# Two attention layers on one core: weight pieces ahead of second products in each slot of TensorE's order

## The chip, the cores and the metric

The kernel runs on one core of one Trainium2 chip. The metric is the device time of one execution in microseconds, the median of several runs. Before the change it was 2770.5 us (3 runs, 2767.24 to 2772.18).

## The reference

Two attention blocks run one after the other on x of shape (8, 512, 32, 32), that is 8 batches of 512 channels by 1024 positions, in float32. Layer 0 has 8 heads of 64 channels, layer 1 has one head of 512.

```python
# layer 0
xn = group_norm(x, norm_w, norm_b)                       # 32 groups, eps 1e-5
qkv = einsum('oc,bchw->bohw', qkv_w, xn) + qkv_b         # 8 heads, ch = 64
w = softmax(einsum('bct,bcs->bts', q * scale, k * scale), axis=-1)
a = einsum('bts,bcs->bct', w, v)
x = x + (einsum('oc,bchw->bohw', proj_w, a) + proj_b)
# layer 1
hn = group_norm(x, gn_gamma, gn_beta)                    # eps 1e-6
q, k, v = conv1x1(hn, q_w, q_b), conv1x1(hn, k_w, k_b), conv1x1(hn, v_w, v_b)
attn = softmax(einsum('bci,bcj->bij', q, k) * c ** -0.5, axis=-1)
x = x + conv1x1(einsum('bcj,bij->bci', v, attn), proj_w, proj_b)
```

## The kernel before

Every matrix product is made of float16 pairs: each operand is a hi and a lo part, and three matmuls (hi hi, hi lo, lo hi) stand for one. For layer 1 the weights are multiplied together beforehand, so that a batch needs G (the merged query and key weights times the normalised x, called z1; G and z1 give the scores) and U (z1 times value and projection in one).

**Periods and slots.** The program is a list of periods b = -1 to 8 of 72 slots each (`ALL_SLOTS`, line 101). In period b layer 0 of batch b and layer 1 of batch b-1 are worked on together. A slot holds one unit: 128 rows of scores by 1024 columns, of layer 0 for 64 slots and of layer 1 at slots 30, 35, ... 65 (`L1_AT`, line 66). The scores of two layer-0 units (two heads) are made together in the slot of the first of the two. A unit's way: scores on TensorE; row maximum (line 1033) and bias (line 1038) on VectorE; exponential on ScalarE (line 894); hi part on ScalarE (line 908); lo part on GpSimd (line 1353) or, for units whose probabilities are normalised early (layer 1 and layer-0 units 12 to 43), on VectorE (line 1055); a transposing DMA from SP's queue three slots after the unit's slot; the second product five slots after the unit's slot.

**Pieces.** After the scores of its slot, TensorE does the pieces of the slot, in the order of `PIECES_AT` (line 204). A piece fills one of the two PSUM banks called `work`. There are second products (`pv0` of layer 0, one for four units, 48 matmuls of 256 columns and for some 8 small ones that spread the inverse sums, line 721; `pv1` of layer 1, 96 matmuls of 128 columns), pieces on weights (`qkv`, `g`, `u`, `proj`; 12 matmuls of 512 columns, or 48 of 128), and the small sums of the group norm (`gn`). Which slot has which piece is set by tables written out by hand (lines 74 to 80). In periods 1 to 6 a second product and a weight piece share the slots 0, 8, 12, 16, 20, 24, 28, 32 and 67; slots 0 and 67 have a `pv0` and a `pv1` beside the weight piece. In slots 37, 42, 47, 52, 57 and 62 there are second products alone.

**Banks.** A piece's bank is its number in the whole list modulo 2, so that it waits for the evacuation of the piece two before it, whichever that is:

```python
def bank(piece):
    return work[:, PIECE_NO[piece] % 2, :]
...
before = PIECES[PIECE_NO[piece] - 2]
if before in STAGE_NO:
    pe.wait_ge(staged, STAGE_NO[before] + 1)
elif before in RESID_NO:
    pe.wait_ge(resid_done, RESID_NO[before] + 1)
...
else:
    pe.wait_ge(evacuated, EVAC_NO[before] + 1)
```

`staged` is ScalarE's copy of a q, k, v, G or U piece (lines 925, 927), after which ScalarE makes its hi part (930) and GpSimd, one slot later, its lo part (1358). `resid_done` is VectorE's sum of a projection piece and x (line 1115), made one slot later than the piece's slot, after ScalarE scaled it (935). `evacuated` is VectorE's evacuation of a second product (`pv0`: lines 1081, 1084, 1087, or 1072 and 1076; `pv1`: 1095, 1099). GpSimd makes the lo part of an evacuated raw `pv0` (1364).

**The engines' own orders.** Each engine runs through the same list of slots. VectorE in a slot: row maximum and bias of the slot's unit; residual sums of the pieces of the slot before; conversions of z (1137); inverse sums; lo split of the unit two slots back; then the evacuations of this slot's second products; then the group norm's small steps. ScalarE: exponential and hi parts, normalisations of z (957), then the stages of this slot's pieces. GpSimd: lo part of the unit two slots back, lo part of this slot's `pv0`, the norm coefficients (1375 to 1381, at slot 14 for layer 1), lo parts of z (1389), then lo parts of the pieces staged in the slot before. Scores of a pair of units need the exponential two units before the first of the pair's second (three PSUM buffers for scores, `slot_free`, line 681).

Of the kernel before, what the change touches and what calls it, by code (L numbers as in the profile page):

```python
# [100 lines left out]
ALL_SLOTS = [(b, s) for b in PERIODS for s in range(SLOTS)]  # L101


def z0_at(b):
    return Z0_FIRST if b == -1 else Z0_AT
# [6 lines left out]
def has_l1(b):  # L112
    return 1 <= b <= B


def has_next(b):
    return -1 <= b < B - 1


def earlier(b, s, lag):  # L120

    g = (b + 1) * SLOTS + s - lag
    return g // SLOTS - 1, g % SLOTS


def unit_at(b, s):

    if s in L1_AT:
        return (1, L1_AT[s]) if has_l1(b) else None
    return (0, L0_AT[s]) if has_l0(b) else None  # L130
# [13 lines left out]
GROUPS_AT = {slot: [] for slot in ALL_SLOTS}  # L144
# [38 lines left out]
def second_products_at(b, s):  # L183
    found = []
    pb, ps = earlier(b, s, PV0_LAG)
    if pb >= -1 and (pb, ps) in UNIT_NO:
        layer, u = unit_at(pb, ps)
        if layer == 0 and u % 4 == 3:
            found.append(("pv0", pb, u // 4))
    found += PV1_SLOTS.get((b, s), [])  # L190
    return found


def sums_at(b, s):
    found = []
    if has_l1(b) and s in GN1_SUMS:
        found.append(("gn", 1, b - 1, GN1_SUMS.index(s)))
    if has_next(b) and s in GN0_SUMS:
        found.append(("gn", 0, b + 1, GN0_SUMS.index(s)))
    return found  # L200

PIECES_AT = {slot: second_products_at(*slot) + GROUPS_AT[slot] + sums_at(*slot) for slot in ALL_SLOTS}
PIECES = [piece for slot in ALL_SLOTS for piece in PIECES_AT[slot]]
PIECE_NO = {piece: i for i, piece in enumerate(PIECES)}

# [81 lines left out]
def build(nc, x, w, y, consts, scratch, scratch_tops, scratch_wide):  # L289
    ctx = ExitStack()  # L290
    with ctx:
# [195 lines left out]
        with nc.Block() as block:  # L487

            @block.sync
            def _(sp):  # L490
# [49 lines left out]
                def turn(k, layer, b, u):  # L540
                    if layer == 0:
                        tile, head = b * UNITS0 // 2 + u // 2, u % 2
                        dst, before = probs_t0[:, tile % RING0, head], (0, b, u - 2 * RING0)
                        if u < 2 * RING0:
                            before = (0, b - 1, u - 2 * RING0 + UNITS0)
                    else:
                        n = b * TT + u
                        dst, before = probs_t1[:, n % RING1], (1, b, u - RING1)
                        if u < RING1:
                            before = (1, b - 1, u - RING1 + TT)  # L550
                    wait_lo(sp, k)
                    if before in UNIT_SLOT:
                        sp.wait_ge(piece_done, consumer_no(unit_no(*before)) + 1)
                    sp.dma_start_transpose(dst.rearrange("p s j t -> p (s j) t"), probs_both[k % BOTH_SLOTS])\
                      .then_inc(turned[k % BOTH_SLOTS], DMA_INC)
# [59 lines left out]
                for b, s in ALL_SLOTS:  # L615
                    turned_slot = earlier(b, s, 3)
                    if turned_slot in UNIT_NO:
                        layer, u = unit_at(*turned_slot)
                        turn(UNIT_NO[turned_slot], layer, turned_slot[0] - layer, u)
                    for piece in PIECES_AT.get(earlier(b, s, 2), ()):  # L620
                        if piece[0] == "qkv":
# [36 lines left out]
            def _(pe):  # L658
# [216 lines left out]
                for b, s in ALL_SLOTS:  # L875
                    if (b, s) == (-1, 53):
                        product_m()
                    if (b, s) in UNIT_NO:
# [3 lines left out]
                        elif u % 2 == 0:  # L882
                            scores0(UNIT_NO[(b, s)], b, u // UNITS_PAIR, u % UNITS_PAIR // 2)
                    for piece in PIECES_AT[(b, s)]:
                        make[piece[0]](piece)
# [3 lines left out]
            def _(act):  # L889
# [112 lines left out]
                for b, s in ALL_SLOTS:  # L1002
# [11 lines left out]
                    if has_next(b):  # L1014
                        normalise(0, b + 1, z0_at(b).get(s, ()))
                    for piece in PIECES_AT[(b, s)]:
                        if piece in STAGE_NO:
# [10 lines left out]
            def _(dve):  # L1028
# [7 lines left out]
                def row_bias(k, layer):  # L1036
                    dve.wait_ge(neg_max_done, k + 1)
                    v.tensor_scalar(exp_bias[:, k % BANKS0:k % BANKS0 + 1], neg_max[:, k % BANKS0:k % BANKS0 + 1],  # L1038
                                    exp_scale[:, layer:layer + 1], LN_PSC, ALU.mult, ALU.add).then_inc(bias_done, 1)

                def invert_sums(k, tile):
                    dve.wait_ge(exp_done, k + 1)
                    cols = row_cols(tile)
                    v.reciprocal(row_inv[:, cols], row_sum[:, cols]).then_inc(inv0_done, 1)
# [251 lines left out]
                for b, s in ALL_SLOTS:  # L1296
                    if b == -1:
                        prepare_first(s)
                    if (b, s) in UNIT_NO:
                        row_max(UNIT_NO[(b, s)])  # L1300
                        row_bias(UNIT_NO[(b, s)], unit_at(b, s)[0])
                    for piece in PIECES_AT.get(earlier(b, s, 1), ()):
                        if piece in RESID_NO:
# [9 lines left out]
                    if back in UNIT_NO:  # L1313
# [3 lines left out]
                        elif u % 2 == 1:  # L1317
                            invert_sums(UNIT_NO[back], u // 2)
                    for piece in PIECES_AT[(b, s)]:
                        if piece[0] == "pv0":  # L1320
# [136 lines left out]
```

## Time and profile before

| | |
|---|---|
| median of 3 runs | 2770.5 us |
| the profiled execution | 2774.0 us |
| its span, first to last instruction | 2772.2 us |
| TensorE busy | 2586.8 us, 93% |
| VectorE, ScalarE, GpSimd busy | 1845.6, 1838.0, 1234.5 us |
| mean granted TensorE clock | 0.976 |

The span is cut into what each engine does in order of time. A timeline row gives start, duration, engine, source line, operation, what it writes and reads, and how many instructions were merged; in brackets stands the idle time of the engine ahead of it and what ended that. Period 3 starts at 984.1 us and period 4 at 1308.05; the periods 1 to 6 are 322.7 to 325.1 us long, and the same slot has nearly the same picture in each, so that rows of period 3 stand for all.

### The profile page before, as it was taken

Reading aid. Unit: us, or ns where it says so; the run is one execution under the profiler, and the core shown is the slowest. Engines: PE = TensorE matmul, PEld = TensorE weight load, DVE = VectorE, ACT = ScalarE, POOL = GpSimd, SP = SyncE. Lnnn points to the kernel's source line nnn. Section 1 sums busy time; section 2 is a strip of 40 time slices with the busy share of each in tenths; the row PEclk is TensorE's granted clock in tenths of the full one; section 3 lists DMA queues with packets and bytes.
Section 4 is the critical chain, followed back from the end, with each engine's and each line's share of the span. In section 5 each row is a group of like instructions: output and inputs, shape, how many; then the busy total and the mean of one; then the engine's idle time right before and its main releaser. Section 6 shows DMA issues by size and latency. Waiting matters only on the chain.

```text
span 2772.2 us, 60044 instructions
## 1 busy us (share of the span) xinstructions
PE 2586.8 (93%) x24704; PEld 1597.0 (58%) x24704; DVE 1845.6 (67%) x3456; ACT 1838.0 (66%) x2585; POOL 1234.5 (45%) x891
## 2 busy tenths in 40 slices
PE   8788899999999999999999999999999999999798
PEld 5455454665556655566545655566655655466446
DVE  4587567766767667675777667676676756776524
ACT  3756677666876678666776668766786667766441
POOL 3503664256622665236641566326552356414330
PEclk9978899999999999999999999999999999999899
DMA  6988797879778987789877897788977889678603
GB/s 200 177 143 176 156 191 142 155 148 190 151 144 159 173 185 137 138 163 180 178 134 155 156 189 147 138 163 178 182 142 139 167 169 178 136 127 155 159 16 77
DMA packets 1324529, 429.28 MB, mean 155 GB/s; under 512 B 1249120, under 2 KB 1297632, under 8 KB 1320800
## 3 DMA queue, kind: packets, MB, share of 16 engines
q1 hardware_dynamic: 1321616, 420.20, 77.5%
q10 hardware_dynamic: 2640, 5.24, 0.5%
q8 instruction: 195, 3.19, 0.5%
q14 instruction: 78, 0.64, 0.1%
HBM read 99.51 MB, written 23.07 MB: 44 GB/s over the span
## 4 chain that ended last, share of the span: by engine, by line
PE 72%; DVE 14%; DMA 6%; ACT 3%; issue 3%; POOL 2%; SPq 0%; ACTq 0%; DVEq 0%
PE work L664 42%; PE work L747 10%; PE scores L699 9%; PE scores L664 8%; DMA probs_t<-probs_hl 6%; DVE small L1033 5%; DVE probs_hl L1055 3%; DVE work L1095 1%; ACT probs L894 1%; PE work L853 1%; ACT probs_hl L908 1%; PE work L721 1%; POOL probs_hl L1353 1%; DVE small L1038 1%; PE scores L863 1%
## 5 line engine op out<-in xcount | busy, mean ns | idle before, releaser
L894 ACT ACTIVATE probs<-scores,small 128x1024 f32<-128x1024 f32 x576 | 689.7, 1197 | 578.3 <-DVE small L1038 577.2
L1033 DVE TENSOR_REDUCE small<-scores 128x1 f32<-128x1024 f32 x576 | 700.4, 1216 | 474.9 <-PE scores L699 276.7
L1353 POOL TENSOR_TENSOR probs_hl<-probs,probs_hl 128x1024 f16<-128x1024 f32 x256 | 546.3, 2142 | 59.8 <-ACT probs_hl L908 58.8
L1358 POOL TENSOR_TENSOR nat<-staging,nat 128x512 f16<-128x512 f32 x192 | 262.4, 1367 | 691.5 <-ACT nat L930 690.5
L1055 DVE SCALAR_TENSOR_TENSOR probs_hl<-probs,small,probs_hl 128x1024 f16<-128x1024 f32 x320 | 447.2, 1398 | 14.4 <-ACT probs_hl L908 14.4
L747 PE MATMUL work<-probs_t,nat 128*64 128x256 f16 x6144 | 373.6, 280 | 47.2 <-DMA probs_t<-probs_hl 46.3
L699 PE MATMUL scores<-nat 64*128 64x512 f16 x3072 | 386.0, 385 | 33.3 <-ACT probs L894 32.3
L664 PE MATMUL work<-z,wqkv_pair 128*128 128x512 f16 x1536 | 365.1, 391 | 49.1 <-DVE pv_staging L1087 22.1
L747 PEld LDWEIGHTS work<-probs_t,nat 128*64 128x64 f16 x6144 | 342.9, 113 | 77.0 <-issue 43.4
L908 ACT ACTIVATE probs_hl<-probs,small 128x1024 f16<-128x1024 f32 x320 | 363.9, 1137 | 13.7 <-DVE small L1051 13.7
L664 PE MATMUL work<-probs_t,att_u 128*128 128x128 f16 x6144 | 353.9, 219 | 12.7 <-ACT staging L927 7.4
L664 PEld LDWEIGHTS work<-probs_t,att_u 128*128 128x128 f16 x6144 | 343.9, 98 | 26.5 <-issue 12.7
L664 PE MATMUL scores<-x_z,g 128*128 128x512 f16 x1536 | 341.9, 379 | 0.0
L664 PEld LDWEIGHTS work<-z,wqkv_pair 128*128 128x128 f16 x1536 | 145.8, 100 | 251.6 <-issue 50.4
L908 ACT ACTIVATE probs_hl<-probs 128x1024 f16<-128x1024 f32 x256 | 268.3, 1048 | 15.5 <-DMA probs_t<-probs_hl 13.1
L699 PEld LDWEIGHTS scores<-nat 64*128 64x128 f16 x3072 | 131.3, 95 | 240.5 <-issue 61.8
L664 PEld LDWEIGHTS scores<-x_z,g 128*128 128x128 f16 x1536 | 148.3, 98 | 179.6 <-issue 6.4
L1095 DVE TENSOR_SCALAR work<-work,small 128x128 f32<-128x128 f32 x256 | 87.9, 412 | 198.1 <-PE work L664 197.9
L927 ACT ACTIVATE staging<-work,small 128x512 f32<-128x512 f32 x192 | 130.1, 678 | 134.6 <-PE work L664 126.8
L664 PEld LDWEIGHTS work<-wqkv_pair,z 128*128 128x128 f16 x3072 | 174.5, 98 | 20.7 <-issue 12.2
L1358 POOL TENSOR_TENSOR att_u<-staging,att_u 128x512 f16<-128x512 f32 x64 | 94.3, 1474 | 203.5 <-ACT att_u L930 203.5
L664 PE MATMUL work<-wqkv_pair,z 128*128 128x128 f16 x3072 | 183.0, 220 | 0.1
(112 smaller groups left out, 2600.4 us busy)
## 6 DMA issues: line engine op xcount, KB each, us to landing
wide<-w_wide SPq DMA_DIRECT2D x23, 1024.0 KB, 5.9
wide<-x SPq DMA_DIRECT2D x21, 1024.0 KB, 5.7
y<-x_z SPq DMA_DIRECT2D x32, 512.0 KB, 4.4
wqkv_pair<-w_pairs SPq DMA_DIRECT2D x31, 512.0 KB, 5.1
probs_t<-probs_hl SPq DMA_TRANSPOSE x576, 4.5
z_staging<-x SPq DMA_DIRECT2D x32, 256.0 KB, 3.9
att_u<-x SPq DMA_DIRECT2D x16, 512.0 KB, 4.9
wqkv_pair<-w_pairs SPq DMA_DIRECT2D x31, 256.0 KB, 4.0
```

Source lines behind the costliest of these rows:

```text
L664: mm = nc.tensor.matmul(out, lhs(a), rhs(c), start=(i + k == 0), stop=(i == len(terms) - 1 and k == 2))
L699: mm = nc.tensor.matmul(scores[:, (k + head) % BANKS0, half, :], nat[rows, 0, a, tile * P:tile * P + P], nat[rows, 1, c, cols_of(half)], s ...
L721: return nc.tensor.matmul(out, row_inv[:, col:col + 1].broadcast_to([P, rows]), ident, start=True, stop=True)
L747: mm = nc.tensor.matmul(out[rows, 0:2 * P], v_cur[:, a, kt, rows], probs_t0[:, lowest:lowest + step + 1:step, head, c, kt, :], start=(kt + ...
L894: nc.scalar.activation(probs32[k % P32_SLOTS], scores[:, k % BANKS0, :, :].rearrange("p a t -> p (a t)"), ACT.Exp, bias=exp_bias[:, k % BA ...
L908: nc.scalar.activation(probs_hi[k % BOTH_SLOTS], probs32[k % P32_SLOTS], ACT.Copy, scale=scale)\
L927: nc.scalar.activation(stg[:, m % 2, :], bank(piece), ACT.Identity, scale=QSC, bias=bias)\
L1033: v.tensor_reduce(neg_max[:, k % BANKS0:k % BANKS0 + 1], scores[:, k % BANKS0, :, :], AX.XY, ALU.max, negate=True).then_inc(neg_max_done, 1)
L1055: v.scalar_tensor_tensor(probs_lo[k % BOTH_SLOTS], probs32[k % P32_SLOTS], row_inv[:, row_col(layer, u)], probs_hi[k % BOTH_SLOTS], ALU.mu ...
L1095: v.tensor_scalar(part, part, out_scale[:, 1:2], b_out1[:, o:o + 1], ALU.mult, ALU.add)\
L1353: g.tensor_tensor(probs_lo[k % BOTH_SLOTS], probs32[k % P32_SLOTS], probs_hi[k % BOTH_SLOTS], ALU.subtract).then_inc(lo_by_gpsimd, 1)
L1358: g.tensor_tensor(split_home(piece, 1), stg[:, STAGE_NO[piece] % 2, :], split_home(piece, 0), ALU.subtract).then_inc(split_done, 1)
```

## The change

In each slot the pieces on weights now come first, then the second products, then the group norm's sums. All engines take their order from the same list, and the bank of a piece follows from its place in it.

```diff
-PIECES_AT = {slot: second_products_at(*slot) + GROUPS_AT[slot] + sums_at(*slot) for slot in ALL_SLOTS}
+PIECES_AT = {slot: GROUPS_AT[slot] + second_products_at(*slot) + sums_at(*slot) for slot in ALL_SLOTS}
```

## Rows read from the trace of the kernel before

**Rows 1.** Busy time, share of span and instructions of each engine (the page).

```profile
PE 2586.8 (93%) x24704; PEld 1597.0 (58%) x24704; DVE 1845.6 (67%) x3456; ACT 1838.0 (66%) x2585; POOL 1234.5 (45%) x891
```

**Rows 2.** TensorE's waits in the whole span: us in total, times, longest.

```profile
PE work L747 <- DMA probs_t<-probs_hl: 46.3, 24, 4.1
...
PE work L664 <- DVE pv_staging L1087: 22.1, 7, 3.2
```

**Rows 3.** Timeline of TensorE, slots 8 and 9 of period 3.

```profile
1019.20 0.66 PE L721 MATMUL work<-ident_gavg,small 128*64 128x128 f32 x8
1019.68 2.79 PE L747 MATMUL work<-probs_t,nat 128*64 128x256 f16 x48
1022.40 5.35 PE L664 MATMUL work<-att_u,wide 128*128 128x512 f16 x24
```

**Rows 4.** Timeline of VectorE, slots 8 and 9 of period 3.

```profile
1022.51 0.42 DVE L1081 COPY norm_staging<-work 128x256 f32<-128x256 f32 x1 [0.41 <-PE work L747]
...
1023.31 0.41 DVE L1087 TENSOR_TENSOR pv_staging<-work,norm_staging 128x256 f32<-128x256 f32 x1
1023.64 1.21 DVE L1033 TENSOR_REDUCE small<-scores 128x1 f32<-128x1024 f32 x1
1024.89 0.21 DVE L1038 TENSOR_SCALAR small<-small 128x1 f32<-128x1 f32 x1
...
1026.06 0.69 DVE L1115 TENSOR_TENSOR x_z<-work,att_u 128x512 f32<-128x512 f32 x1 [0.95 <-ACT work L935]
```

**Rows 5.** Timeline of TensorE, slots 16 and 17 of period 3.

```profile
1049.22 1.47 PE L699 MATMUL scores<-nat 64*128 64x512 f16 x12 [0.20 <-ACT probs L894]
...
1053.83 2.76 PE L664 MATMUL work<-z,wqkv_pair 128*128 128x512 f16 x12
...
1059.80 4.45 PE L664 MATMUL work<-z,wqkv_pair 128*128 128x512 f16 x12 [3.21 <-DVE pv_staging L1087]
```

**Rows 6.** Timeline of GpSimd, slots 12 to 14 of period 3.

```profile
1040.68 0.81 POOL L1364 TENSOR_TENSOR att_u<-pv_staging,att_u 128x128 f16<-128x128 f32 x2 [4.11 <-DVE pv_staging L1087]
...
1047.98 1.27 POOL L1381 TENSOR_TENSOR small<-small 128x4 f32<-128x4 f32 x1
```

**Rows 7.** Timeline of VectorE, slots 13 and 14 of period 3.

```profile
1040.52 1.21 DVE L1033 TENSOR_REDUCE small<-scores 128x1 f32<-128x1024 f32 x1
...
1047.92 1.28 DVE L1055 SCALAR_TENSOR_TENSOR probs_hl<-probs,small,probs_hl 128x1024 f16<-128x1024 f32 x1
```

**Rows 8.** Timeline of ScalarE, slots 14 to 16 of period 3.

```profile
1050.01 1.51 ACT L957 ACTIVATE att_u<-x_z,small 128x512 f32<-128x512 f32 x2
...
1056.54 1.21 ACT L894 ACTIVATE probs<-scores,small 128x1024 f32<-128x1024 f32 x1 [0.24 <-DVE small L1038]
...
1059.47 0.68 ACT L927 ACTIVATE staging<-work,small 128x512 f32<-128x512 f32 x1
```

**Rows 9.** Windows around slot 17: busy per engine (instructions), granted clock, DMA.

```profile
1056.00:1066.00 10.00, 6.79 (x29) 2.30 (x28) 8.12 (x17) 8.89 (x13) 6.31 (x6) 0.83 0.76 149
...
2028.00:2038.00 10.00, 7.06 (x38) 2.98 (x39) 9.78 (x19) 9.51 (x15) 6.68 (x6) 1.00 0.81 147
```

**Rows 10.** Timeline of VectorE, ScalarE and TensorE, slots 1 to 4 of period 3.

```profile
996.30 1.21 DVE L1033 TENSOR_REDUCE small<-scores 128x1 f32<-128x1024 f32 x1
...
1002.46 1.21 ACT L894 ACTIVATE probs<-scores,small 128x1024 f32<-128x1024 f32 x1 [0.50 <-DVE small L1038]
...
1003.81 1.47 PE L699 MATMUL scores<-nat 64*128 64x512 f16 x12 [0.20 <-ACT probs L894]
```

**Rows 11.** Timeline of TensorE, ScalarE and VectorE, slots 67 and 68 of period 3.

```profile
1286.11 2.81 PE L747 MATMUL work<-probs_t,nat 128*64 128x256 f16 x48 [1.99 <-DMA probs_t<-probs_hl]
...
1288.26 1.19 ACT L894 ACTIVATE probs<-scores,small 128x1024 f32<-128x1024 f32 x1
...
1288.85 5.53 PE L664 MATMUL work<-probs_t,att_u 128*128 128x128 f16 x96
...
1298.41 1.22 DVE L1033 TENSOR_REDUCE small<-scores 128x1 f32<-128x1024 f32 x1 [1.89 <-PE scores L699]
```

## The prediction

> **What bounds the kernel now.** I read the busy shares first: TensorE (PE) is busy for 93% of the span, VectorE and ScalarE for two thirds each, GpSimd for 45% [rows 1]. So the end is set by TensorE's instruction stream plus its idle time, about 185 us (2772.2 less 2586.8). The list of waits then says what ended TensorE's idle time: the transposed probabilities (46.3 us in 24 waits) and the evacuation of a second product (22.1 us in 7) ahead of everything but the scores' own wait [rows 2]. Last I laid TensorE's timeline against the hand-written order, slot by slot. Idle time recurs in the same slots of each of the eight periods. Of the transposes' 46.3 us only 15.6 lie in a slot that the change touches (slot 67: seven waits of 1.5 to 3.7 us); nearly all the rest is in slots that hold second products alone, and stays.
>
> **What the change touches.** It adds and removes no instruction. 66 slots hold both kinds: 0, 8, 12, 16, 20, 24, 28, 32 and 67 of periods 1 to 6, the first eight of these in period 7, and 12, 16, 24, 67 in period 0. In each a weight piece (2.76 us, 12 matmuls) goes ahead of a second product (3.27 us with its spread sums, 5.5 more for one of layer 1) [rows 3, 11]. TensorE's own work is the same. Three things follow. (a) The second product ends one weight piece later, and so does its evacuation. (b) VectorE and GpSimd run their own queues in order and sit at that evacuation until it can go: behind it on VectorE are the next slot's row maximum, residual sum and lo split, behind it on GpSimd the lo parts of staged pieces and the norm coefficients. (c) The two PSUM banks alternate by a piece's number, so the neighbours that share a bank change: two weight pieces around a second product now share one. SP's queue keeps its order; its weight loads of pieces moved ahead can only go earlier, the transposes behind GpSimd's lo parts up to 2.8 us later, and their readers are five slots off. I take both at nothing; if that cover were gone it would show as longer waits in slot 67.
>
> **Slot 8 to 9 (periods 1 to 7): a new stall.** Now: second product 1019.20 to 1022.47, projection piece 2, piece 3 right behind it at 1025.01, as its bank was that of the second product, evacuated by 1023.72 [rows 3, 4]. After: piece 2 from 1019.20 to 1021.96, second product to 1025.17, and piece 3 needs the bank of piece 2. That is freed by VectorE's residual sum, which in the code stands one slot later: behind att_of_pv0 of slot 8, the row maximum and the bias of unit 9. From the start of the evacuation to the start of the bias instruction is 1024.89 - 1022.51 = 2.38 us; 0.13 more to the residual sum and 0.69 for it make 3.2 [rows 4]. VectorE can start only once the second product ends, 1025.17 + 0.04, so piece 3 starts at 1028.45 in place of 1025.01: 3.4 us. ScalarE scales piece 2 while the second product runs, so that is not the wait. Nothing hides it, since TensorE has nothing queued between: 7 x 3.4 = **+24.1 us**.
>
> **Slots 12 to 17 (7 periods): the norm coefficients come late.** In slot 12 the lo part of the second product on GpSimd starts at 1040.68 and GpSimd has no idle time from there until the coefficients are out at 1049.25, 8.6 us later [rows 6]. The evacuation moves by one weight piece, 2.76 us, and so the coefficients come at about 1052.1. ScalarE's first normalisation (1050.01 now) needs them, 2.1 us later than it runs today. Between it and the stage of q in slot 16 (1059.47 to 1060.15 now) stand the stage of slot 14, exponentials 15 and 16, two hi parts and three normalisations, and ScalarE's idle time among them is 0.24 us [rows 8], so the lag goes through: that stage ends at about 1062.4 (0.1 of the 2.25 is VectorE's, whose z conversions lag too). Today the q piece of slot 17 waits 3.21 us, until 1059.80, for the evacuation of slot 16's second product [rows 5]. After the change it no longer waits for that but for its new bank neighbour, q of slot 16. Even without the GpSimd shift that would be ready only at 1060.2, 0.4 us later than now: the wait changes its name and does not go. With the shift it is 1062.45: +2.65 us. Of this 0.4 appears already at the scores of slot 16 [rows 5], as the row maximum of unit 13 [rows 7] stands behind the later evacuation and pushes exponentials 13 and 14 on ScalarE. 7 x 2.65 = **+18.6 us**.
>
> A rule of the Trainium skill bears on that GpSimd chain. The row: one coefficient step takes 1.27 us where it meets the lo split of unit 12 on VectorE, which runs at 1047.92 [rows 6, 7]; its shorter sisters are 0.20. The Trainium skill (SBUF — State Buffer, SBUF: two separate sides) says that GpSimd and a VectorE instruction with two SBUF inputs hold a shared port pair exclusively. The trace agrees with the rule here; after the change the collision would fall on another GpSimd instruction of the chain, so by the rule the chain moves by 2.77 give or take 1.07, 7.5 us in seven periods.
>
> **Slot 0 to 4 (periods 2 to 7).** The layer-1 product and its evacuation end 2.8 us later, so the maximum of unit 1 behind it starts at 999.1 (996.30 now), exponential 1 at 1000.6. Behind that stand one scaling and hi 1 on ScalarE, and exponential 2 ends at 1004.5 in place of 1003.67; the scores of slot 4 wait for it already (0.20) and start 0.85 later [rows 10]. 6 x 0.85 = **+5.1 us**.
>
> **Slot 67.** Now the second product waits 1.99 us for its transposes, the layer-1 product follows at 1288.85, q3 behind it [rows 11]. After, q3 fills the wait. But the layer-1 product now shares q3's bank, and ScalarE stages q3 only after exponential 67 (ends 1289.45 [rows 11]): 1290.2 with 0.7 for it, so the product starts 1.4 us later than now. TensorE still gains 2.76 - 1.4, as q3 is no longer behind it. But the product's evacuation stands ahead of the row maximum of unit 68, on which slot 70's scores hang; VectorE has 1.89 us idle there now [rows 11] and after the change none, so slot 70 comes only 0.45 earlier: the gain is the wait less 1.55. Periods 2 to 6 (waits 1.5 to 2.95) give back 2.4 us in all, period 0 (no layer-1 product) 1.8, and period 1, which has no wait, loses 1.55: **-2.6 us**.
>
> **Slots 20, 24, 28, 32.** Here the banks are staged in time by ScalarE on either order; row maxima move 1.5 to 3 us later but stay ahead of the scores that need them. I find +0.15 in slot 28 and -0.37 in slot 20 of two periods: **+0.3 us**. If that slack of about 0.7 us were gone, a few tenths in each of 28 slots, at most 10 us.
>
> **The clock.** In slot 17 a gap of 3.1 to 3.2 us is followed in five of seven periods by a granted clock near 0.83 over the stretch, with the 12 matmuls at 4.45 us in place of 2.76; in two the clock stays at 1.00 [rows 5, 9]. So a stall of 3.3 in slot 9 costs on top 5 x 1.69 = 8.4 us, and slot 17's, now near 5 us, falls in all seven: 2 x 1.69 = 3.4 more. **+11.8 us**, between 0 and 24 (2 x 7 x 1.69).
>
> **Sum.** 24.1 + 18.6 + 5.1 - 2.6 + 0.3 + 11.8 = +57.3 us on the profiled execution's 2774.0 (span 2772.2 and 1.8 around it), which is 3.5 above the median of 2770.5. On the median: **2828 us**, 2.1% slower.
>
> **Rivals.**
> 1. Only the slot 9 stall (the coefficients' lag is taken up by ScalarE's or GpSimd's slack): without 18.6 and 3.4, 2806. For it: GpSimd's spans are rough. Against: GpSimd shows no idle time in the chain. 0.14.
> 2. Only the lag: slot 9's stall is absent because the residual sum is not what frees the bank in time: without 24.1 and 8.4, 2795. 0.06. In substance a rule speaks for this one. Trainium skill (Perfetto Trace Analysis, Matmuls): groups of matmuls should rotate through banks so that one's evacuation overlaps the next group; here piece 2 would have the whole second product for it. The trace bears the rule out only where the evacuating engine is not itself waiting for that product.
> 3. Faster: the transposes' waits of slot 67 (15.6) and the slot 17 wait (22.1) with its clock loss (8.4) both vanish, and nothing new waits: 2770.5 - 46 = 2724. It decides by whether the stage of q in slot 16 ends before TensorE's second product would, 1053.83 + 2.76 = 1056.6 [rows 5]; now it ends at 1060.15 [rows 8]. 0.05.
> 4. The gains and losses cancel within 0.2% (5.5 us, about what a measurement here can tell from no change), or the order isn't changed in effect: 2771. 0.03.
> 5. Both stalls and more: clock losses at their upper end, 12 more, and the loss of slack in slots 20 to 32: 2850. 0.10.
> The forecast itself, both stalls, has 0.62.
>
> **The range.** 2798 takes in rival 1 and the clock at nothing; 2850 takes in the clock's upper bound and half of rival 5. Left out are rivals 2 to 4 and the top of 5, about 0.18. Faster 0.06, within 0.2% 0.03, slower 0.91.
>
> **What would show it.** After: a new row in TensorE's waits, work <- VectorE's residual sum (line 1115), 7 times at about 3.3 us; the wait on pv_staging (line 1087) gone and in its place one on ScalarE's stage (line 927), 7 times about 5 us; ScalarE idle for the coefficients (line 1381) before line 957; slot 4's scores waiting about 1 us for the exponential. A missing line 1115 row refutes the first term, an unchanged start of line 957 against the scores of slot 14 the second. Slot 17 running through without a wait would make the sign wrong.

## The result and the profile after

The changed kernel takes **2852.76 us** (median of 4 runs, 2849.37 to 2855.83) against 2768.87 us (4 runs, 2766.81 to 2772.18): ratio 1.0308 [1.0295, 1.0321], slower by 84 us. The forecast of +57 (2828, range 2798 to 2850) has the right sign and is too small. One execution of one kernel below (the load of weights ahead of the transpose) took 4409.45 us at a mean granted clock of 0.557, where all others have 0.966 to 0.982, and is left out of its numbers.

The profiled execution of the changed kernel took 2855.7 us, its span is 2853.9 us, 81.7 longer than before. Its busy times (the page's first part), beside [rows 1]:

```profile
PE 2615.6 (92%) x24704; PEld 1599.1 (56%) x24704; DVE 1857.7 (65%) x3456; ACT 1837.8 (64%) x2585; POOL 1238.6 (43%) x891
```

The same 24704 matmuls are busy 28.8 us longer. The other 52.9 us of the 81.7 are new idle time. The forecast had 11.8 and 45.5. How much of the 28.8 us is lower clock can be worked out from the granted clock: each stretch of busy time, times what its clock was short of 1.00, adds up to 55.0 us before and 79.9 after, so that 24.9 us are. The other 3.9 are not: in slots 0 to 4, 12 to 16 and 20 to 28 of most periods TensorE is busy 0.1 to 0.2 us longer at a granted clock of 1.00. TensorE's waits (in total, times, longest), beside [rows 2]:

```profile
PE scores L699 <- ACT probs L894: 41.5, 31, 5.1
PE work L747 <- DMA probs_t<-probs_hl: 33.7, 17, 4.1
PE work L664 <- ACT staging L927: 26.1, 36, 2.5
PE work L664 <- DMA wqkv_pair<-w_pairs: 25.2, 8, 4.1
PE work L664 <- DVE x_z L1115: 25.0, 9, 3.4
PE work L664 <- POOL z L1389: 21.5, 7, 9.1
...
PE work L664 <- ACT staging L925: 8.4, 7, 1.2
```

The forecast wait on the residual sum (L1115) is there and the one on pv_staging (L1087, 22.1 us) is gone. The transposes' wait has lost most of slot 67's part. A wait that no step of the forecast had is there too: weight pieces wait 25.2 us for their weights. The wait on L925 was 2.9 us in 7, ahead of slot 32's weight piece; its row is 8.4 now, in slot 14, while slot 32's wait has moved ahead of the second product (3.9 us in 7).

I cut TensorE's stream into the same stretches of slots in both traces and summed what each stretch lost, over periods 0 to 7, as idle time and as busy time, and how much of the busy time is low clock (worked out from the rows of TensorE's timeline and the granted clock; each is good to some tenths):

| slots | idle | busy | of it low clock | forecast idle + clock |
|---|---|---|---|---|
| 0 to 4 | +5.2 | +0.8 | 0.0 | +5.1 |
| 4 to 8 | +1.4 | +1.8 | +1.7 | 0 |
| 8 to 12 | +22.1 | +12.7 | +12.2 | +24.1 + 8.4 |
| 12 to 16 | +7.1 | +0.7 | 0.0 | +2.8 |
| 16 to 20 | +13.3 | +5.0 | +4.1 | +15.8 + 3.4 |
| 20 to 36 | +4.8 | +3.5 | +1.6 | +0.3 |
| 36 to 66 | -0.4 | +8.1 | +8.3 | 0 |
| 66 to 72, periods 0 to 6 | -1.9 | -1.5 | -1.3 | -2.6 |
| ahead of period 0, and behind slot 66 of period 7 | +1.2 | -2.1 | -1.7 | 0 |

**Slots 8 and 9.** Timeline of TensorE in the changed kernel, period 3, beside [rows 3]:

```profile
1053.04 2.76 PE L664 MATMUL work<-att_u,wide 128*128 128x512 f16 x12
1055.73 0.66 PE L721 MATMUL work<-ident_gavg,small 128*64 128x128 f32 x8
1056.22 2.79 PE L747 MATMUL work<-probs_t,nat 128*64 128x256 f16 x48
1062.30 4.45 PE L664 MATMUL work<-att_u,wide 128*128 128x512 f16 x12 [3.29 <-DVE x_z L1115]
```

and VectorE beside [rows 4]:

```profile
1059.05 0.43 DVE L1081 COPY norm_staging<-work 128x256 f32<-128x256 f32 x1 [3.11 <-PE work L747]
...
1059.85 0.41 DVE L1087 TENSOR_TENSOR pv_staging<-work,norm_staging 128x256 f32<-128x256 f32 x1
1060.18 1.21 DVE L1033 TENSOR_REDUCE small<-scores 128x1 f32<-128x1024 f32 x1
1061.43 0.21 DVE L1038 TENSOR_SCALAR small<-small 128x1 f32<-128x1 f32 x1
1061.56 0.68 DVE L1115 TENSOR_TENSOR x_z<-work,att_u 128x512 f32<-128x512 f32 x1
```

Read the two together: VectorE itself stands idle 3.11 us for the second product, then does evacuation, maximum and bias before the residual sum, which ends at 1062.24; TensorE starts at 1062.30. The wait is 3.29 to 3.35 us in each of seven periods.

**Slots 13 to 17.** Timeline of TensorE, beside [rows 5]:

```profile
1083.86 1.47 PE L699 MATMUL scores<-nat 64*128 64x512 f16 x12
1086.57 2.85 PE L664 MATMUL work<-wqkv_pair,z 128*128 128x128 f16 x48 [1.24 <-ACT staging L925]
1089.36 1.47 PE L699 MATMUL scores<-nat 64*128 64x512 f16 x12
1093.97 4.13 PE L664 MATMUL work<-z,wqkv_pair 128*128 128x512 f16 x12 [3.14 <-DMA wqkv_pair<-w_pairs]
...
1101.24 2.76 PE L664 MATMUL work<-z,wqkv_pair 128*128 128x512 f16 x12
...
1112.35 2.76 PE L664 MATMUL work<-x_z,wide 128*128 128x512 f16 x12 [1.19 <-ACT staging L927]
```

There are waits of 1.24 in slot 14, 3.14 in slot 16 and 1.19 in slot 19, and none in slot 17. The piece of slot 16 waits for its weights. SP's queue issues the load of slot 16's weights behind a transpose, after the change

```profile
1086.40 1.98 SPq L554 DMA_TRANSPOSE probs_t<-probs_hl  x1
1088.44 0.95 SPq L561 DMA_DIRECT2D wqkv_pair<-w_pairs  x1
```

and before it:

```profile
1044.72 1.99 SPq L554 DMA_TRANSPOSE probs_t<-probs_hl  x1
1046.77 0.94 SPq L561 DMA_DIRECT2D wqkv_pair<-w_pairs  x1
```

Counted from the start of slot 14's scores (1083.86; before, 1044.76 by TensorE's timeline), the load is issued at 4.58 instead of 2.01, since the transpose stands behind GpSimd's lo part. Its reader could have started at 6.97 (1090.83, the end of slot 16's scores) where before it started at 9.07. It started at 10.11.

The coefficients' chain, GpSimd and ScalarE, beside [rows 6, 8]:

```profile
1082.36 0.81 POOL L1364 TENSOR_TENSOR att_u<-pv_staging,att_u 128x128 f16<-128x128 f32 x2 [6.80 <-DVE pv_staging L1087]
1083.13 1.16 POOL L1358 TENSOR_TENSOR nat<-staging,nat 128x512 f16<-128x512 f32 x1
1084.25 2.13 POOL L1353 TENSOR_TENSOR probs_hl<-probs,probs_hl 128x1024 f16<-128x1024 f32 x1
...
1087.45 1.99 POOL L1375 TENSOR_TENSOR small<-small 128x4 f32<-128x4 f32 x1
...
1090.63 0.20 POOL L1381 TENSOR_TENSOR small<-small 128x4 f32<-128x4 f32 x1
```

```profile
1083.70 1.21 ACT L894 ACTIVATE probs<-scores,small 128x1024 f32<-128x1024 f32 x1 [4.55 <-DVE small L1038]
...
1085.93 0.58 ACT L925 ACTIVATE staging<-work 128x512 f32<-128x512 f32 x1
...
1090.87 1.52 ACT L957 ACTIVATE att_u<-x_z,small 128x512 f32<-128x512 f32 x2 [1.46 <-POOL small L1381]
...
1100.41 0.67 ACT L927 ACTIVATE staging<-work,small 128x512 f32<-128x512 f32 x1
```

ScalarE now stands idle 1.46 us for the coefficients. Against slot 14's scores the coefficients are out at 6.97 instead of 4.49, 2.48 later; the first normalisation starts at 7.01 instead of 5.25, 1.76 later, as before the change ScalarE came to it only 0.76 us after the coefficients. The first step of the coefficients (L1375) now takes 1.99 us beside VectorE's lo split:

```profile
1087.01 1.56 DVE L1055 SCALAR_TENSOR_TENSOR probs_hl<-probs,small,probs_hl 128x1024 f16<-128x1024 f32 x1
```

Before the change, with the lo split only later (1047.92), it took 1.01:

```profile
1045.77 1.01 POOL L1375 TENSOR_TENSOR small<-small 128x4 f32<-128x4 f32 x1
```

The stage of q in slot 13 ends at 1086.51, and TensorE starts slot 14's piece right then.

**Slots 65 to 70**, TensorE after the change, with the granted clock of two windows behind it (columns: window, length, busy us and instructions of PE, PEld, DVE, ACT, POOL, granted clock, DMA share, GB/s):

```profile
1322.04 4.45 PE L664 MATMUL work<-z,wqkv_pair 128*128 128x512 f16 x12 [2.06 <-POOL z L1389]
...
1334.52 5.53 PE L664 MATMUL work<-probs_t,att_u 128*128 128x128 f16 x96 [0.73 <-ACT staging L927]
...
1344.96 1.47 PE L699 MATMUL scores<-nat 64*128 64x512 f16 x12 [0.81 <-ACT probs L894]
```

```profile
1062.00:1067.00 5.00, 4.70 (x16) 1.69 (x18) 1.00 (x3) 1.19 (x3) 3.17 (x2) 0.66 0.77 145
...
1322.00:1325.00 3.00, 2.96 (x8) 1.05 (x9) 0.19 (x1) 1.35 (x3) 3.00 (x2) 0.51 0.97 300
```

Before, the same piece of slot 65, behind the same gap:

```profile
1279.37 2.76 PE L664 MATMUL work<-z,wqkv_pair 128*128 128x512 f16 x12 [2.06 <-POOL z L1389]
```

A granted clock of 0.51 is the lower level, 1.2 GHz. The gap of slot 65 is 2.06 us in both traces; in the six periods 1 to 6 it was followed by the low clock once before and six times after.

### The profile page after: what moved, and what is told of

The parts are those of the page before. It is cut to its first block, busy times and chain, and to the rows that moved or that the text cites. A ratio compares the mean times of both kernels' runs of the same rounds, so it can differ in the third digit from the quotient of the medians.

```text
span 2853.9 us, 60044 instructions
## 1 busy us (share of the span) xinstructions
PE 2615.6 (92%) x24704; PEld 1599.1 (56%) x24704; DVE 1857.7 (65%) x3456; ACT 1837.8 (64%) x2585; POOL 1238.6 (43%) x891
## 4 chain that ended last, share of the span: by engine, by line
PE 67%; DVE 14%; DMA 6%; ACT 4%; POOL 4%; issue 4%; SPq 1%; ACTq 0%; DVEq 0%
PE work L664 38%; PE work L747 10%; PE scores L699 8%; PE scores L664 8%; DVE small L1033 5%; DMA probs_t<-probs_hl 4%; DVE probs_hl L1055 2%; DVE work L1095 2%; DMA wqkv_pair<-w_pairs 2%; ACT probs L894 2%; POOL probs_hl L1353 1%; ACT probs_hl L908 1%; PE work L721 1%; PE work L853 1%; DVE x_z L1099 1%
## 5 line engine op out<-in xcount | busy, mean ns | idle before, releaser
L1358 POOL TENSOR_TENSOR nat<-staging,nat 128x512 f16<-128x512 f32 x192 | 275.4, 1435 | 650.3 <-ACT nat L930 650.0
L664 PE MATMUL work<-z,wqkv_pair 128*128 128x512 f16 x1536 | 379.6, 401 | 52.8 <-DMA wqkv_pair<-w_pairs 25.2
L664 PE MATMUL work<-probs_t,att_u 128*128 128x128 f16 x6144 | 353.8, 219 | 17.8 <-ACT staging L927 11.8
L664 PEld LDWEIGHTS work<-probs_t,att_u 128*128 128x128 f16 x6144 | 343.8, 98 | 31.7 <-ACT staging L927 15.6
L664 PE MATMUL work<-att_u,wide 128*128 128x512 f16 x768 | 185.9, 397 | 28.8 <-DVE x_z L1115 23.2
L664 PE MATMUL work<-x_z,wide 128*128 128x512 f16 x768 | 174.3, 383 | 23.5 <-issue 12.7
L1364 POOL TENSOR_TENSOR att_u<-pv_staging,att_u 128x256 f16<-128x256 f32 (+1 forms) x85 | 46.0, 552 | 337.8 <-DVE pv_staging L1087 337.8
```

Of the source, the lines that this page charges most:

```text
L664: mm = nc.tensor.matmul(out, lhs(a), rhs(c), start=(i + k == 0), stop=(i == len(terms) - 1 and k == 2))
L1358: g.tensor_tensor(split_home(piece, 1), stg[:, STAGE_NO[piece] % 2, :], split_home(piece, 0), ALU.subtract).then_inc(split_done, 1)
L1364: last = g.tensor_tensor(lo, pvs0[:, PV0_RAW_NO[piece] % 2, cols], hi, ALU.subtract)
```

## Experiments

Each edit is on the kernel before unless it says "on the changed kernel". The kernel before, run beside them, had medians of 2767.2 to 2769.0 us. An edit with a FIRST line moves lines below it by 2, so that L1117 is the residual sum. The FIRST form, with the tuple that the entry names:

```diff
-PIECES_AT = {slot: second_products_at(*slot) + GROUPS_AT[slot] + sums_at(*slot) for slot in ALL_SLOTS}
+FIRST = (8,)
+PIECES_AT = {(b, s): (GROUPS_AT[(b, s)] + second_products_at(b, s) if s in FIRST
+                      else second_products_at(b, s) + GROUPS_AT[(b, s)]) + sums_at(b, s) for b, s in ALL_SLOTS}
```

### Slot 9's stall

**Only slot 8 changed**, FIRST = (8,).

> The order of before, with the weight piece first in slot 8 alone (periods 1 to 7; period 0 has no weight piece there). Theory, queue order: the projection piece of slot 9 waits 3.3 us for VectorE's residual sum, which stands behind the evacuation, and runs at the lower clock after it; 4.8 us from slot 8 to 10 in each of 7 periods, about +33 us, 2802. Rival, the clock alone: the stall exists only as a knock-on of waits elsewhere; within 10 us of before, 2769 to 2779.

2806.58 us, 1.0143 [1.0119, 1.0167]. Its wait:

```profile
PE work L666 <- DVE x_z L1117: 23.2, 7, 3.4
```

The one slot costs 38.9 us in the median, near half of the whole loss; in its profiled execution slots 8 to 10 lost 22.2 us idle and 8.1 busy.

**The residual sum ahead of the evacuation**, on the changed kernel: VectorE makes slot 8's sum in slot 8.

```diff
 # VectorE, slot s
-for piece in PIECES_AT.get(earlier(b, s, 1), ()):
-    if piece in RESID_NO: residual0(piece)
+if s != 9:
+    for piece in PIECES_AT.get(earlier(b, s, 1), ()):
+        if piece in RESID_NO: residual0(piece)
 ...
+if s == 8:
+    for piece in PIECES_AT[(b, s)]:
+        if piece in RESID_NO: residual0(piece)
 # then the evacuations of this slot's second products
```

> The changed kernel, and VectorE makes the residual sum of slot 8's projection piece ahead of that slot's evacuation, no longer one slot later. Theory, queue order: the wait on line 1115 goes from TensorE's list and the 4.8 us in each of 7 periods with it: 2853 - 33 = 2820. Rival, the bank: two weight pieces that share a bank around a second product leave too little time whatever VectorE's order is; then 2853 less at most 5.

2804.31 us, 1.0139 [1.0113, 1.0166]: 48 us below the changed kernel. TensorE's piece follows the second product without a wait:

```profile
1038.66 2.79 PE L747 MATMUL work<-probs_t,nat 128*64 128x256 f16 x48
1041.38 2.76 PE L664 MATMUL work<-att_u,wide 128*128 128x512 f16 x12
```

So the place of the residual sum in VectorE's queue is the cause, not the sharing of a bank as such. The gain is more than the 33 us expected. TensorE is busy 2586.4 us, 29.2 less than in the changed kernel. By the cut only 11.6 of these lie in slots 8 to 12, which with 22.7 of idle time makes 34 us at the place of the edit; most of the rest lies in stretches whose waits the edit hardly touches, 5.6 in slots 16 to 18, 8.3 in slots 20 to 36 of period 0, 3.1 in slots 36 to 66. No run tells whether the edit brought those about.

### Slots 12 to 17

**Slots 12 and 16**, FIRST = (12, 16).

> The order of before, with the weight piece first in slots 12 and 16 alone. Theory: the stretch from slot 12 to 24 lengthens as in the changed kernel, by 1.0 at slot 14 (stage of q at slot 13), about 1.1 from 16 to 20 and 0.7 after, in each of 7 periods, and 6 us in period 0: +25 us, 2794. Rival, slots are not independent and the stretch there owes its length to slot 20's own swap or the late arrival from slot 9's stall: under +12 us, below 2781.

2789.78 us, 1.0074 [1.0053, 1.0094], +22.1, so these slots lose it by themselves. The wait on the weights is as in the changed kernel:

```profile
PE work L666 <- DMA wqkv_pair<-w_pairs: 23.5, 8, 3.7
```

**Slot 12 alone**, FIRST = (12,).

> The order of before, with the weight piece first in slot 12 alone. Theory, GpSimd's and VectorE's lag: 1.0 us at slot 14 (stage of q behind exponential 13, that behind row maximum 13, that behind the later evacuation) and norm coefficients about 1.8 us later against the scores, so that slot 17's wait grows from 3.2 to 4.4 to 5 us: +2.2 to 2.8 in each of 7 periods and 0 to 3 for the clock, 2784 to 2790. Rival: the lag runs into slack and only the 1.0 stays, 2775.

2783.06 us, 1.0042 [1.0029, 1.0056]. Slots 14 and 17 of period 3:

```profile
1048.74 2.85 PE L666 MATMUL work<-wqkv_pair,z 128*128 128x128 f16 x48 [1.24 <-ACT staging L927]
...
1062.91 1.47 PE L666 MATMUL work<-z,wqkv_pair 128*128 128x512 f16 x6 [2.55 <-DVE pv_staging L1089]
```

+14.1, at the lower end of what was expected. The wait of slot 14 comes from slot 12 alone. (The 6 matmuls are those ahead of the window's end.) Period 3 is the exception in slot 17: a wait of 1.27 for the transposes in slot 16 took part of it there. In the six other periods slot 17 waits 3.4 to 4.0 us, where 4.4 to 5 was expected and 3.1 to 3.2 is the kernel before's.

**Slot 16 alone**, FIRST = (16,).

> The order of before, with the weight piece first in slot 16 alone. In the kernel before, the q and k weights land 17.8 us after the start of the scores of slot 12, and the piece would be wanted at 16.1. Theory: a wait of 1.7 us for the load at slot 16, then 1.7 for ScalarE's stage at slot 17 in place of 3.2 at once; +0.4 a period in 7, 1.7 to 5 in period 0, and 0 to 8 us less for the clock, as no single gap is 3 us long: 2764 to 2776. Rival: the load wait of the changed kernel (3.1 a period) belongs to slot 16's swap by itself, not to GpSimd's lag in slot 12: +1.4 more a period, above 2780.

2767.11 us, 0.9996 [0.9983, 1.0008]. In period 3 the gap of 3.21 us is split into 1.78 for the weights in slot 16 and 1.75 for ScalarE in slot 17: the wait changes its name and does not go. No wait for the load is longer than 2.2 us here, so that of 3.14 in the changed kernel needs slot 12's change too.

**The load of weights ahead of the transpose**, on the changed kernel: SP does `weights_after` of slot 14 first.

```diff
 # SP, slot s
+if s == 14:
+    for piece in PIECES_AT.get(earlier(b, s, 2), ()):
+        if piece[0] == "qkv": weights_after(piece)
 ... turn(...)   # transpose of the unit three slots back
-for piece in PIECES_AT.get(earlier(b, s, 2), ()):
-    if piece[0] == "qkv": weights_after(piece)
+if s != 14: ... (as before)
```

> The changed kernel, and SP issues the q and k weight load of slot 14 ahead of that slot's transpose (unit 11), which waits for GpSimd. Theory, two waits in a row of which the longer rules: the wait for the load at slot 16 (25 us in 8) goes, and slot 17's q piece waits for ScalarE's stage of slot 16's instead, about as long: 2853 less 0 to 8. Rival, the load is the cost by itself: 2853 - 25 - 8 for the clock = 2820.

2845.4 us (3 executions, 2843.08 to 2849.41), 1.0281 [1.0256, 1.0306], 7 us below the changed kernel and within what was expected. The wait on the weights is gone and comes back one slot later, on ScalarE's stage (lines are 5 further down, so this is L927, which had 26.1 us in 36):

```profile
PE work L669 <- ACT staging L932: 49.6, 30, 4.4
...
1092.08 4.20 PE L669 MATMUL work<-z,wqkv_pair 128*128 128x512 f16 x12 [4.42 <-ACT staging L932]
```

This is the wait that the forecast had in slot 17, 4.42 where it said near 5, and with it the wait of slot 19 is gone. By the cut slots 12 to 20 lose 15.6 us of idle time here and 20.4 in the changed kernel; of the 4.8 between them 4.0 are period 0's, whose load waits and which has no such stage behind it. In periods 1 to 7 the late load only takes the place of the stage's wait.

**The product's lo part behind the coefficients**, on the changed kernel: GpSimd makes `lo_of_att` of slot 12 in slot 14, right after `norm_coefs`.

```diff
 # GpSimd, slot s
-for piece in PIECES_AT[(b, s)]:
-    if piece in PV0_RAW_NO: lo_of_att(piece)
+if s != 12: ... (as before)
 ... norm_coefs(...)   # slot 14
+if s == 14:
+    for piece in PIECES_AT[(b, 12)]:
+        if piece in PV0_RAW_NO: lo_of_att(piece)
```

> The changed kernel, and GpSimd makes the lo part of slot 12's second product behind the norm coefficients of slot 14 in place of ahead of them; everything else as changed. Theory: GpSimd's queue is what makes the transpose of unit 11, the weight load behind it on SP and the coefficients late; the load wait at slot 16 (25 us in 8) shrinks to under 5, slot 17's wait is at most 3.5, slot 14's 1.2 stays: 2853 less 12 to 22, 2831 to 2841. Rival, VectorE's evacuation and the norm sums behind it set the coefficients: 2850 to 2855.

2819.51 us, 1.0179 [1.0161, 1.0198]: 33 us below the changed kernel, more than expected. Slots 16 and 17 of period 3 and the wait on the weights:

```profile
1075.17 2.76 PE L664 MATMUL work<-z,wqkv_pair 128*128 128x512 f16 x12 [1.12 <-DMA wqkv_pair<-w_pairs]
...
1082.71 2.76 PE L664 MATMUL work<-z,wqkv_pair 128*128 128x512 f16 x12 [1.57 <-ACT staging L927]
```

```profile
PE work L664 <- DMA wqkv_pair<-w_pairs: 8.2, 7, 1.8
```

Of the 37 us that its profiled execution is shorter than the changed kernel's, 23 lie in slots 16 to 20; another 10 are less busy time in slots 8 to 12 and 58 to 66, where the edit changes the waits little. GpSimd's wait for the second product delays both the coefficients and, through its lo part of unit 11, the transpose and the load behind it. Without it slots 16 to 20 lose nothing against the kernel before (idle 0.6 us less, busy 4.3 less). The wait of slot 14 stays at 1.25.

**And the evacuation of slot 12 behind the maximum of unit 13**, on the last kernel: VectorE makes `att_of_pv0` of slot 12 in slot 13, after the bias.

```diff
 # VectorE, slot 13, after row maximum and bias
+if s == 13:
+    for piece in PIECES_AT[(b, 12)]:
+        if piece[0] == "pv0": att_of_pv0(piece)
 ...
 for piece in PIECES_AT[(b, s)]:
-    if piece[0] == "pv0": att_of_pv0(piece)
+    if piece[0] == "pv0" and s != 12: att_of_pv0(piece)
```

> The changed kernel with slot 12's lo part behind the coefficients on GpSimd (as in h_attlo, 2819.5), and on VectorE slot 12's evacuation behind the row maximum and bias of slot 13. Theory, VectorE's queue: row maximum 13 and exponential 13 start 3 to 4 us earlier, TensorE's wait on line 925 at slot 14 (8.4 us in 7) is gone: 2819 - 7 = 2812, down to 2805 with what follows at slot 17. Rival, ScalarE's own work sets that stage: the wait stays, 2817 to 2823.

2820.23 us, 1.0185 [1.0169, 1.0201], no gain over the last. That is the time of the rival and not its reason: the 7.4 us that slots 12 to 16 lost are gone, but slots 16 to 20 lost 9.9 more than there, as a longer wait for the stage and the low clock behind it:

```profile
1082.64 4.45 PE L664 MATMUL work<-z,wqkv_pair 128*128 128x512 f16 x12 [2.35 <-ACT staging L927]
```

So the wait of slot 14 comes from VectorE's queue (evacuation, maximum, exponential, stage of q), but it only stands in front of the next one.

### Both repairs, and the other slots

**Both repairs**, on the changed kernel: the residual sum ahead of the evacuation and the lo part behind the coefficients, as above.

> The changed kernel with both queue repairs: the residual sum of slot 8's piece ahead of the evacuation on VectorE, and slot 12's lo part behind the coefficients on GpSimd. Theory, the losses are the sum of waits behind these two queues: 2853 - 48 - 33 = 2772, within 8. Rival, the two gains overlap through the clock or another wait takes over: above 2785.

2784.31 us (2779.08 to 2797.51), 1.0069 [1.0047, 1.0091]. Two edits of two queues give back 68 of 84 us and leave TensorE's order as the change has it. That is 12 short of the expected 2772: alone they gave 48 and 33, and in the profiled executions 17 and 14 us of these lay away from the place of each edit. The time lies between the theory's and the rival's, and the executions of this kernel spread over 18 us.

**Slots 20 to 32**, FIRST = (20, 24, 28, 32).

> The order of before, with the weight piece first in slots 20, 24, 28 and 32. Theory, each swap there costs by itself a few tenths (0.75 from slot 20 to 24, 0.1 from 24 to 28 and from 28 to 30): +7 us, 2775. Rival, these were the backlog of slots 12 to 17 carried on: within 2 us of before, 2768.

2776.11 us, 1.0024 [1.0012, 1.0036], +7.1. Its profiled execution has 5.0 us more idle time in slots 20 to 24, 1.6 of it in period 0. In each of periods 1 to 7 TensorE waits about 0.6 us in slots 20 and 21 for ScalarE's stage, where before it waited 0.4 in two of them and not in the others:

```profile
1081.96 2.75 PE L666 MATMUL work<-x_z,wide 128*128 128x512 f16 x12 [0.60 <-ACT staging L929]
```

**Slot 0**, FIRST = (0,).

> The order of before, with the weight piece first in slot 0 alone. Theory: the scores of slot 4 wait 0.8 us longer for exponential 2 in periods 2 to 7 and 0.5 in period 1: +5 to 6 us, 2773. Rival: it is caught up by slot 8: 2767 to 2769.

2778.16 us (2772.62 to 2781.86), 1.0033 [1.0021, 1.0045], +10.9. In its profiled execution slots 0 to 4 lost 5.6 us as forecast and slots 4 to 8 lost 4.0, 3.3 of it in period 1. The median is 5 us above what was expected; the profiled execution's span is only 4.7 above that of the kernel before, so the cut does not explain the rest.

**Slot 67**, FIRST = (67,).

> The order of before, with the weight piece first in slot 67 alone. Theory: the transposes' wait there goes (13.7 us in all but period 7), but 0.74 us a period come back at the layer-1 product, whose bank neighbour ScalarE stages late, and 0.6 at slot 70: -2 to -5 us and up to 5 either way for the clock; 2762 to 2770. Rival: the whole wait is gained, 2755.

2764.94 us, 0.9986 [0.9975, 0.9997], -2.7 and the only single part whose interval lies below 1, though by 0.14%, where the forecast had about 0.2% as what can be told from no change.

**Slots 16 and 67**, FIRST = (16, 67), the two that cost nothing.

> The order of before, with the weight piece first in slots 16 and 67 alone, the two that cost nothing by themselves. Theory, they are independent: 0 to -2 and -3 to -4, together 2762 to 2766, 0.1 to 0.2% faster than before. Rival: the clock takes it back, 2767 to 2772.

2770.07 us, 1.0007 [0.9995, 1.0019]: the gain of slot 67 is not there, and the expected 2762 to 2766 is missed. In its profiled execution slots 66 to 72 are 3.6 us shorter as in slot 67's kernel, but slots 58 to 66 are busy 5.9 us longer, at slot 65's unchanged gap.

The parts nearly add up: 38.9 (slot 8), 22.1 (12 and 16), 7.1 (20 to 32), 10.9 (0) and -2.7 (67) make +76 of the measured +84.

### In search of a faster kernel

**Layer 1's second product ahead of layer 0's** in slots 36 to 67 and 0, so that it fills the wait for the transposes, which [rows 2] has as the longest.

```diff
 # second_products_at
-return found
+return found[::-1] if s in list(range(36, 68)) + [0] else found
```

> The order of before, and in slots that hold a second product of each layer that of layer 1 goes first (its transposes are seven slots old). No weight piece is moved. Theory: the layer-0 product's waits for its transposes in slots 47, 57 and 67 (38 us in all) and slot 42's 1.1 a period go, at no new wait, since VectorE evacuates the one during the other: 2769 - 35 to 45 = 2724 to 2734. Rival: the later second product ends later too, and its evacuation and lo part hold VectorE, GpSimd and SP as in the changed kernel: 2760 or more.

2774.06 us, 1.0025 [1.0012, 1.0037]: missed by 40 or more. In the profiled execution, at 2764.48 us the shortest of its twelve, slots 36 to 58 got 40.6 us shorter as expected, but slots 58 to 66 got 35.7 longer, since the work that follows came to its z chunks before GpSimd had made them (21.5 us in the kernel before):

```profile
PE work L664 <- POOL z L1389: 49.5, 13, 9.5
...
1243.67 2.75 PE L664 MATMUL work<-z,wqkv_pair 128*128 128x512 f16 x12 [3.37 <-POOL z L1389]
...
1274.20 2.76 PE L664 MATMUL work<-z,wqkv_pair 128*128 128x512 f16 x12 [3.24 <-POOL z L1389]
```

**The same with FIRST = (16,) and the lo part behind the coefficients.**

> Candidate for a faster kernel: the order of before with layer 1's second product first (as in the kernel above), the weight piece first in slot 16 alone, and GpSimd's lo part of slot 12's second product behind the norm coefficients. Theory: the above, and slot 17's 3.2 us and its clock loss (1.2 a period) shrink as load and coefficients come earlier: 10 to 25 us less than the kernel above. Rival: slot 17 is bound by ScalarE's sum of work from slot 14 to 17 and gives nothing: the same as the kernel above.

2775.98 us, 1.003 [1.0019, 1.0042], as its rival had it: no gain over the last. Slot 17 waits 3.60 to 3.67 us for ScalarE's stage in each of periods 1 to 7: here moving the coefficients forward gains nothing. No kernel that I ran beats the kernel before by more than 0.14%.

## Why the prediction was right in sign and short in size

In the profiled execution the sum fell 24 us short (81.7 against 57.3): 17 in TensorE's busy time, where the forecast had only the clock (13 are low clock), and 7 in its idle time (4.5 more than forecast in slots 20 to 36, 1.8 in slots 12 to 20, 1.4 in slots 4 to 8, 0.7 in slots 66 to 72 and 1.2 at the two ends, less 2.0 in slots 8 to 12). The steps that failed are the clock's term, whose upper bound was too low, and two terms taken at nothing or nearly so: the weight loads and the slots 20 to 32.

**Slot 8 to 9: right.** Forecast 7 x 3.4, measured 3.29 to 3.35 in seven periods and 22.1 us net, on the row that the forecast named. The Trainium skill's rule (Perfetto Trace Analysis, Matmuls) that groups should rotate through banks, so that one's evacuation overlaps the next group, spoke for rival 2 and is not borne out in this place: the bank was rotated, but its evacuation stood in VectorE's queue behind the wait for the product it was to overlap, and moving it out of there took the wait away.

**Slot 0 to 4: right.** +0.8 in each of periods 2 to 7, total 5.2 idle. Behind it slots 4 to 8 of period 1 lost 3.2 us, idle time and low clock, that the forecast did not have.

**Slots 12 to 17: the delay of the coefficients right, its place and two of its links wrong.** The idle time of slots 12 to 20 is 20.4 us, forecast 18.6. That the two are close is partly luck: periods 1 to 7, of which the forecast spoke, lost 15.7, and period 0, for which it counted nothing, 4.6 (with 1.9 of busy time on top). The coefficients were 2.48 late, forecast 2.85, and the first normalisation 1.76, forecast 2.1. The Trainium skill (SBUF — State Buffer, SBUF: two separate sides) has GpSimd and a VectorE instruction with two SBUF inputs hold the shared port pair one at a time, and the collision moved as that made one expect: L1381 went from 1.27 us [rows 6] to 0.20, and L1375 from 1.01 to 1.99; the chain's length stayed. The forecast wait in slot 17 was there once the load was out of its way (4.42).

But the step "SP's queue keeps its order; its weight loads of pieces moved ahead can only go earlier ... I take both at nothing" failed. The load stands behind a transpose that waits for GpSimd, which waits for the product; and its reader lost the second product that had covered it. That is 25.2 us in 8 waits, and not in slot 67, where the forecast looked for it. In periods 1 to 7 it takes the place of the wait in slot 17, and what is left of ScalarE's lag comes out in slot 19; moving the load ahead gave back only 7 us.

The second failed link is slot 14: I counted the late maximum of unit 13 only at the scores of slot 16 (0.4 us) and not at slot 14's piece, which waits for ScalarE's stage of q behind the same exponential: 1.0 in each of seven periods, 7.1 us in all where the forecast had 2.8. It is part of the lag that comes due early: 1.0 here and 4.42 - 3.21 = 1.2 in slot 17 make 2.2, where the forecast had 2.65.

**Slots 20 to 32: undersized.** Forecast +0.3 with an upper bound of 10; changed alone, +7.1, and 4.8 us of idle time in the changed kernel. The banks were not "staged in time by ScalarE on either order": slot 21's piece waits for one.

**Slot 67: the waits right, the sum by luck.** The layer-1 product waits 0.73 for the stage of q3, slot 70's scores 0.81, VectorE has no idle time left there; alone -2.7 us, forecast -2.6. But in period 0, which was to give back 1.8, nothing came back: there slot 68 waits 0.86 us for GpSimd's lo part and slot 71 1.50 for a residual sum. Periods 2 to 6 gave 3.4 of idle time where 2.4 was forecast, and 1.4 of clock. Of the 15.6 us of waits in slot 67 that the prediction read as touched by the change, 3.7 are those of period 7, whose slot 67 holds no weight piece: rival 3 counted them as a gain that could not come.

**The clock: the term that failed by size.** Forecast +11.8, at most 24; measured +28.8 of busy time, of which 24.9 is low clock. At slot 9 the low clock came in six of seven periods, for five forecast; slots 8 to 12 lost 12.2 us by it against 8.4, 1.9 of these in period 0, where slot 8 is not changed. At slot 16 it came in all seven, as forecast for slot 17; slots 16 to 20 lost 4.1 by it, 1.7 of these in period 0, against 3.4. The rest, 9 us, lies where I had no term: above all slot 65, 8.3 us, where nothing about the gap changed, then slots 4 to 8 (1.7) and 20 to 36 (1.6), less 3.0 behind slot 66. My upper bound was built only from the gaps that the change makes.

Why slot 65's gap is followed by the low clock more often after the change stays open. With slot 9's stall repaired it still was in four of six periods, so that stall alone is not the reason. The other kernels speak for some chance in it: the same gap of 2.06 us was followed by the low clock in five of six periods with slot 8 alone changed, in five with slots 16 and 67, whose time is that of the kernel before, and in one with slots 12 and 16. One execution of each kernel was traced, so how much of slot 65's 8.3 us belongs to the change and how much to the execution is not shown. The lower clock of the whole does not look like such chance: the changed kernel's mean granted clock was 0.966 to 0.968 in four executions, the kernel before's 0.975 to 0.980 in all of its own.

## What to carry to other kernels

For each piece that is moved ask three things: which instruction frees its bank and what that one's queue is itself waiting for; which transfer the work that used to stand ahead of it was covering, and what stands ahead of that transfer in its queue; and who is next behind the first wait, as here two of the four repairs (the load's and the evacuation's) only brought the next wait to light. Cost the clock apart from the idle time, by the busy time of the same instructions, and take its range from every gap of the kernel, not only from the new ones. When an order of one engine is changed, the orders of the engines that serve it have to follow: the two small edits of VectorE's and GpSimd's queues were worth 68 of the 84 us.

## What the runs showed of the hardware

The same 24704 matmuls were busy between 2571.6 us (slot 67 alone) and 2615.6 us (the changed kernel), a spread of 44 us, of which 41 are low clock (38.5 and 79.9 us lost to it). A gap of 2.06 us ahead of the same piece was followed by 2.76 us or by 4.0 to 4.45 us for its 12 matmuls, and gaps of 3.1 to 3.4 us likewise by either (5.30 in two periods of the kernel with slot 8 alone changed); I found no rule in these traces that tells which. A GpSimd instruction that meets VectorE's lo split (L1375) took 1.99 us where it takes 1.01 alone, and the one that the split left (L1381) fell from 1.27 to 0.20 us.
